# One reduce over two double banks for the maxima, and a ring of three banks for the scores, in the first attention stage

**Profile.** The page is one execution under the profiler, slowest core; times in us unless marked ns, Lnnn a source line. Parts: engine busy times, 40 slices in busy tenths (PEclk is TensorE's granted clock), DMA queues, the critical chain, the costliest instruction groups (busy, mean ns, idle before and its releaser), DMA issues. The chain is left out here.

```text
span 451.0 us, 8749 instructions; the slowest of 8 cores (441.6 to 451.0 us)
## 1 busy us (share of the span) xinstructions
PE 414.1 (92%) x3236; PEld 291.8 (65%) x3236; DVE 310.3 (69%) x712; ACT 262.1 (58%) x488; POOL 134.8 (30%) x192
## 2 busy tenths in 40 slices
PE   8999899999999999884999998899979998879995
PEld 8438355545445554333788887689757987658984
DVE  5474367989999999105565665777988565998544
ACT  3563367777777778883443532364557852489522
POOL 4549722460730300002500000200657200973010
PEclk9995579999999999996799999699979999999999
DMA  4322440532622300003951000000000000000000
GB/s 105 102 49 60 81 88 13 135 73 56 128 56 47 72 5 1 3 0 100 272 162 32 1 2 0 1 1 1 1 1 0 1 2 1 1 1 0 1 2 23
DMA packets 19163, 19.01 MB, mean 42 GB/s; under 512 B 11159, under 2 KB 16328, under 8 KB 19122
## 3 DMA queue, kind: packets, MB, share of 16 engines
q1 hardware_dynamic: 15410, 12.06, 10.2%
q0 software_dynamic: 3712, 6.41, 6.9%
HBM read 11.84 MB, written 0.79 MB: 28 GB/s over the span
## 5 line engine op out<-in xcount | busy, mean ns | idle before, releaser
L910 DVE TENSOR_REDUCE a1m_maxima<-a1m_side 128x1 f32<-128x512 f32 (+1 forms) x208 | 126.7, 666 | 27.8 <-PE a1m_side L678 27.2
L852 ACT ACTIVATE a1m_probs<-a1m_score 128x1024 f32<-128x1024 f32 (+1 forms) x104 | 106.3, 1024 | 29.3 <-PE a1m_score L741 28.6
L678 PE MATMUL a1m_side<-a_k,a_q 64*128 64x512 f32 (+1 forms) x256 | 77.4, 427 | 0.1
L741 PE MATMUL a1m_score<-a_q,a_k 64*128 64x256 f32 (+1 forms) x416 | 73.1, 312 | 0.9 <-DMA a_q<-a1m_shift_rows 0.9
L678 PEld LDWEIGHTS a1m_side<-a_k,a_q 64*128 64x128 f32 x256 | 39.9, 194 | 43.5 <-issue 20.7
L772 PE MATMUL a1m_o<-a1m_probs,a_v 128*9 128x256 f32 (+1 forms) x832 | 64.8, 384 | 2.8 <-ACT a1m_oT L859 1.5
L741 PEld LDWEIGHTS a1m_score<-a_q,a_k 64*128 64x128 f32 (+1 forms) x416 | 46.8, 183 | 8.9 <-issue 7.1
L2031 ACT ACTIVATE arena<-e_score,e_bias_s,e_inverse_s 128x128 f32<-128x128 f32 (+1 forms) x64 | 30.1, 489 | 6.7 <-DVE e_bias_s L2173 6.5
L341 POOL DMA_DIRECT2D a_k<-a_k_hi x28 | 14.3, 519 | 63.0 <-ACT a1m_shift_rows L827 58.3
L1746 POOL TENSOR_TENSOR e_inverse_s<-e_norms_s,t_minus_half 128x8 f32<-128x8 f32 x16 | 26.6, 1666 | 14.6 <-DVE e_norms_s L2149 14.1
L1741 POOL TENSOR_TENSOR e_rstd_s<-e_var_s,t_minus_half 128x2 f32<-128x2 f32 x8 | 5.6, 701 | 78.7 <-DVE e_var_s L2063 78.6
(11 more groups left out here) (316 smaller groups left out, 876.3 us busy)
## 6 DMA issues: line engine op xcount, KB each, us to landing
arena<-in_L_ffn_W_dram POOLq DMA_DIRECT2D x16, 128.0 KB, 4.2
m_wqkv<-in_L_ffn_wqkv_dram SPq DMA_DIRECT2D x2, 768.0 KB
a_k<-a_k_hi SPq DMA_DIRECT2D x28, 50.0 KB
a_k<-a_k_hi POOLq DMA_DIRECT2D x28, 50.0 KB, 2.4
a_k<-a_k_lo POOLq DMA_DIRECT2D x28, 50.0 KB, 3.3
a_k<-a_k_lo SPq DMA_DIRECT2D x28, 50.0 KB
m_w<-in_L_ffn_W_dram SPq DMA_DIRECT2D x1, 1364.0 KB, 8.0
a_ctx<-in_ctx_dram SPq DMA_DIRECT2D x2, 576.0 KB
```

The costliest lines, as they stand in the source:

```text
L678: mm = pe.matmul(side[bank][:, j * width:(j + 1) * width], q4[b][rows, h0 // 2 + p, qt * P:(qt + 1) * P], k4[n % SLOTS][rows, p, at:at + w ...
L741: return pe.matmul(score_ps[step % 2][0:n, cols], k4[g % SLOTS][rows, p, t * P:t * P + n], q4[b][rows, h0 // 2 + p, :], start=True, stop=True)
L852: act.activation(probs[step % NPB][0:n, :], score_ps[step % 2][0:n, :], ACT.Exp, scale=float(HD1) ** -0.5).then_inc(probs_done, 1)
L910: dve.tensor_reduce(to, from_, X, ALU.max).then_inc(max_done, 1)
```

**Timings so far.**

| | us |
|---|---|
| time, median of 3 runs | 456.34 (450.35 to 456.61) |
| the profiled execution's own time | 452.85 |
| its span, slowest core (7) | 451.0 (cores 441.6 to 451.0) |
| PE / DVE / ACT / POOL busy | 414.1 / 310.3 / 262.1 / 134.8 |
| reduces of the maxima, all (208) | 126.7 |
| exponentials, all (104) | 106.3 |

**Computes.**

```python
def _L0_xattn_ref(x, y, wq, bq, wk, bk, wv, bv, wo, bo):
    # H, D = 16, 8; x: normed tokens (256 a batch entry), y: 1601 x 96 context
    q = (x @ wq + bq).reshape(B, Sq, H, D).transpose(0, 2, 1, 3)
    k = (y @ wk + bk).reshape(B, -1, H, D).transpose(0, 2, 1, 3)
    v = (y @ wv + bv).reshape(B, -1, H, D).transpose(0, 2, 1, 3)
    scores = jnp.einsum('bhqd,bhkd->bhqk', q, k) / jnp.sqrt(D)
    attn = jax.nn.softmax(scores, axis=-1)
    out = jnp.einsum('bhqk,bhkd->bhqd', attn, v)
    return out.transpose(0, 2, 1, 3).reshape(B, Sq, E) @ wo + bo

x = x + jnp.tanh(g_xattn[0]) * _L0_xattn_ref(_layernorm(x), ctx_768, ...)
```

**Modification.** A maxima unit takes two neighbouring side banks, one per head, and one VectorE instruction reduces both. There are two such double banks. The scores, and all units but N and W (the turned outputs and the output projection), draw single banks from a ring of three. The scores of a step take two ring banks, one per head parity, and the exponential is issued as two instructions of 512 columns, each released by its own half. The TensorE products of a unit and a step alternate between upper and lower rows. The weights, the values and the order of the list of units stay.

```diff
--- before.py
+++ after.py
@@ -490,9 +490,10 @@
         o_rows = s.sb("o_rows", [P, TB, D])
         o_cols = s.sb("o_cols", [P, S])
 
-        score_ps = [s.ps(f"score{i}", [P, QH * S]) for i in range(2)]
+
+        side = [s.ps(f"side{i}", [P, 2 * BANK]) for i in range(2)]
+        ring = [s.ps(f"score{i}", [P, BANK]) for i in range(3)]
         o_ps = s.ps("o", [P, BANK])
-        side = [s.ps(f"side{i}", [P, BANK]) for i in range(3)]
 
         sem = s.sem
         spare_full, o_cleared, v9_done = sem("spare_full"), sem("o_cleared"), sem("v9_done")
@@ -508,14 +509,14 @@
         VALUE_STEPS = NGRP * KT
         first_tiles = [u[1:] for u in stream if u[0] == "G"]
 
-        def reader(u, i=0):
+        def reader(u):
 
             what, n, c = u
             if what == "G":
                 return first_k_done, first_tiles.index((n, c)) + 1
             return {"H": (first_q_done, c + 1), "Q": (q_done, 1),
                     "T": (ctxT_done, KCH * n + c + 1), "K": (klo_done, KCH * n + c + 1), "V": (v9_done, KCH * n + c + 1),
-                    "M": (max_done, 2 * (UNITS_PER_GROUP * n + c) + i + 1), "F": (shift_done, n + 1), "N": (o_normed, n + 1),
+                    "M": (max_done, UNITS_PER_GROUP * n + c + 1), "F": (shift_done, n + 1), "N": (o_normed, n + 1),
                     "W": ((ocols_done, y_done)[c % 2], n + 1)}[what]
 
         def top_unit(c):
@@ -523,25 +524,34 @@
             return (c // (TB * (KCH - 1)), c % TB, c // TB % (KCH - 1)) if c < UNITS_PER_GROUP - 1 else None
 
 
-        banks = side + [score_ps[i][:, j * BANK:(j + 1) * BANK] for i in range(2) for j in range(2)]
+        banks = [pair[:, j * BANK:(j + 1) * BANK] for pair in side for j in range(2)] + [bank[:] for bank in ring]
+        PAIRED = 2 * len(side)
+        FIRST = (0, 1)
         first_scores = stream.index(("scores", 0, 0))
 
         def walk():
 
-            use, early, fill, bank_of = 0, 0, 0, {}
+
+            use, turn, fill, bank_of = 0, 0, 0, {}
             for i, u in enumerate(stream):
-                if u[0] in ("scores", "values"):
+                if u[0] == "values":
                     yield u, use, None
+                elif u[0] == "scores":
+                    yield u, use, [PAIRED + (turn + half) % len(ring) for half in range(2)]
+                    turn += 2
                 elif u[0] in ("Glow", "Klow"):
                     yield u, use, bank_of[(u[0][0], *u[1:])]
-                elif i < first_scores and u[0] != "M":
-                    bank_of[u] = len(side) + early % (len(banks) - len(side))
+                elif u[0] == "M":
+                    fill += fill % 2
+                    yield u, use, fill % PAIRED
+                    fill += 2
+                elif i > first_scores and u[0] in "NW":
+                    yield u, use, fill % PAIRED
+                    fill += 1
+                else:
+                    bank_of[u] = PAIRED + turn % len(ring)
                     yield u, use, bank_of[u]
-                    early += 1
-                else:
-                    bank_of[u] = fill % len(side)
-                    yield u, use, bank_of[u]
-                    fill += 1 + (u[0] == "M")
+                    turn += 1
                 use += u[0] in SPARE
 
         def pv_before(step):
@@ -557,7 +567,7 @@
             if g < SLOTS:
                 eng.wait_ge(a.e["k4_filled"], g)
             else:
-                eng.wait_ge(score_full, KT * (g - SLOTS + 1))
+                eng.wait_ge(score_full, 2 * KT * (g - SLOTS + 1))
             if g == NQ:
                 eng.wait_ge(klo_done, 2 * KCH)
 
@@ -651,33 +661,44 @@
 
                 pe.matmul(to[:, 0:at.stop - at.start], a.minus_ident[:], high, start=False, stop=True, skip_group_check=True).then_inc(low_full, 1)
 
-            def tops(u, bank, i):
+            def tiles_of(u):
+                here = top_unit(u[2])
+                return [(here[0], here[1])] if here else [(p, qt) for qt in range(TB) for p in range(QP)]
+
+            def may_top(u, bank):
 
                 what, n, c = u
-                b, h0 = heads_of(n)
-                here = top_unit(c)
-                tiles = [(here[0], here[1])] if here else [(p, qt) for qt in range(TB) for p in range(QP)]
+                b, here = heads_of(n)[0], top_unit(c)
                 at, width = (BANK * here[2], BANK) if here else (NK - REST_W, REST_W)
-                if i == 0 and n == 0:
-                    pe.wait_ge(first_q_done, tiles[-1][0] + 1)
+                if n == 0:
+                    pe.wait_ge(first_q_done, tiles_of(u)[-1][0] + 1)
                     for p in range(QP):
                         if not here or p == here[0]:
                             pe.wait_ge(first_k_done, first_tiles.index((p, (at + width - 1) // BANK)) + 1)
                             if not here:
                                 pe.wait_ge(first_k_done, first_tiles.index((p, at // BANK)) + 1)
-                elif i == 0 and c == 0:
+                elif c == 0:
                     a.keys_placed(pe, n)
                     if n == 1 or n % NQ == 0:
                         for side_of in a.q4_in[b]:
                             pe.wait_ge(side_of, a.QUERIES_PLACED)
-                if bank in last:
-                    pe.wait_ge(*last[bank])
-                last[bank] = reader(u, i)
+                for half in range(2):
+                    if bank + half in last:
+                        pe.wait_ge(*last[bank + half])
+                    last[bank + half] = reader(u)
+
+            def tops(u, bank, i):
+
+                what, n, c = u
+                b, h0 = heads_of(n)
+                here = top_unit(c)
+                at, width = (BANK * here[2], BANK) if here else (NK - REST_W, REST_W)
                 rows = slice(HALF * i, HALF * i + HALF)
-                for j, (p, qt) in enumerate(tiles):
-                    mm = pe.matmul(side[bank][:, j * width:(j + 1) * width], q4[b][rows, h0 // 2 + p, qt * P:(qt + 1) * P],
+                for j, (p, qt) in enumerate(tiles_of(u)):
+                    mm = pe.matmul(banks[bank + i][:, j * width:(j + 1) * width], q4[b][rows, h0 // 2 + p, qt * P:(qt + 1) * P],
                                    k4[n % SLOTS][rows, p, at:at + width], start=True, stop=True)
-                mm.then_inc(max_full, 1)
+                if i == 1:
+                    mm.then_inc(max_full, 1)
 
             def fill_side(u, to):
                 what, n, c = u
@@ -723,40 +744,37 @@
                         mm = pe.matmul(to[:, t * D:(t + 1) * D], o_cols[:, t * P:(t + 1) * P], wo[:], start=True, stop=True)
                 mm.then_inc(spare_full, 1)
 
-            def may_score(step):
+            def may_score(step, bank, half):
                 g, t = divmod(step, KT)
-                if t == 0:
+                if t == 0 and half == 0:
                     pe.wait_ge(shift_in[g % 2], SHIFT_ROWS_IN * (g // 2 + 1))
-                if step >= 2:
-                    pe.wait_ge(probs_done, step - 1)
-                else:
-                    for bank in range(2):
-                        pe.wait_ge(*last[len(side) + 2 * step + bank])
-
-            def score(step, p, i):
+                if bank in last:
+                    pe.wait_ge(*last[bank])
+                last[bank] = (probs_done, 2 * step + half + 1)
+
+            def score(step, p, i, bank):
                 g, t = divmod(step, KT)
                 b, h0 = heads_of(g)
                 n = keys_of(t)
-                rows, cols = slice(HALF * i, HALF * i + HALF), slice(i * BANK + p * S, i * BANK + (p + 1) * S)
-                return pe.matmul(score_ps[step % 2][0:n, cols], k4[g % SLOTS][rows, p, t * P:t * P + n],
+                rows = slice(HALF * i, HALF * i + HALF)
+                return pe.matmul(banks[bank][0:n, p * S:(p + 1) * S], k4[g % SLOTS][rows, p, t * P:t * P + n],
                                  q4[b][rows, h0 // 2 + p, :], start=True, stop=True)
 
-            def scores(step):
-                may_score(step)
+            def scores(step, to):
+                for half in range(2):
+                    may_score(step, to[half], half)
                 for p in range(QP):
-                    for i in range(2):
-                        mm = score(step, p, i)
-                mm.then_inc(score_full, 1)
-
-            def tops_and_scores(u, bank, step):
-
-                tops(u, bank, 0)
-                may_score(step)
-                score(step, 0, 1)
-                score(step, 1, 1)
-                score(step, 0, 0)
-                tops(u, (bank + 1) % len(side), 1)
-                score(step, 1, 0).then_inc(score_full, 1)
+                    for half in range(2):
+                        mm = score(step, p, FIRST[half], to[half])
+                        if p == QP - 1:
+                            mm.then_inc(score_full, 1)
+
+            def tops_and_scores(u, bank, step, to):
+
+                may_top(u, bank)
+                for i in range(2):
```

(42 more changed lines are left out.)

**Forecast.** It took VectorE and TensorE to share the limit while the maxima run, ScalarE becoming almost as full after the change. 456.3 - 3 + 4 + 2.6 + 1.5 = 461.4, net halved to 458 us, range 449 to 467.

**Outcome.** Run time went up by 1.7%.

| | before | after |
|---|---|---|
| time, median of 20 runs, us | 453.02 | 458.30 |
| ratio after / before (95% interval) | | 1.0174 (1.0144 to 1.0204) |
| span of the cores in the profiled execution, us | 441.6 to 451.0 | 449.7 to 454.8 |
| first exponential starts (median of 8 cores), us | 51.9 | 51.7 |
| from there to the last reduce of the maxima, "stretch of the maxima" | 123.4 | 127.8 |

A forecast was written before the change was run, and what follows sets the result against it.

The forecast's parts named there:

- The joint reduce: VectorE in stage one: one reduce of 1024 columns takes about 1.16 us, where two of 512 take 1.24.
- Stalls at the ends of groups and the fourth side bank: Stage one, ends of groups: of 7 us of VectorE saved, only stalls there can gain; 3 us back, with the fourth side bank.
- Two half exponentials: ScalarE: two halves take about 1.18 us against 1.025, 0.155 more for each of 104 steps, 16 us.
- The loop: Steps with maxima: second half's scores wait for the previous step's first exponential; 1.265 us instead of 1.22, 4 us over 87.
- The last 17 steps: Steps without maxima at the end: ScalarE sets the pace, 17 x 0.155 = 2.6 us lost.
- Units moved to the ring: Shift, value and key units put next scores behind both exponentials; 1.5 us, with three banks for the first keys.
- Half of the loss hides in stalls that exist already: Whole sum: steps average 1.40 us against 1.22, so much loss may hide in stalls; net halved, 461.4 to 458.
- The other side: Stage one: VectorE's ends of groups set the average step; 7 us and 3 us of stalls return, 447; over 2% faster 0.08.

**Why the prediction was right in direction and short in size.**

The prediction said 458 us; the kernel took 458.3 at the median of 20 runs. That the two numbers agree is luck. The prediction reached 458 from three runs of before with a median of 456.34, and so it forecast a loss of 1.7 us. Before, over 20 runs, took 453.02: the start was 3.3 us too high, and the loss was larger than forecast by about as much (5.3 us between the medians) or more (1.74% or 7.9 us by the ratio, 8.0 us in stage one by the traces). The direction and the kind of cause (a loop between the exponentials and the scores) were right, the size was not.

**The main cause.** The scores of a step may not start until the first exponential of the step before has freed its bank in the ring of three; the code holds all four products back for it, not only the two that need this bank. That closes a loop of 0.595 us for a half exponential, 0.115 us until the score weights load, and 0.60 us until the next exponential starts: 1.31 us a step, against 1.22 before with the maxima and 1.09 without them. In the last steps, without maxima, this is shown by taking it apart. From the last reduce to the last exponential the kernel took 19.8 us before, 21.1 with the exponential split and four banks kept, 23.2 with the split and the ring of three, and 23.5 in the changed kernel. Of 3.7 us lost there, 1.3 come with the split and 2.1 with the ring; the rest is that the last reduce starts one step earlier in the changed kernel, as the last 15 steps by themselves took 16.8, 17.5, 19.6 and 19.6 us. Over the whole of the exponentials, first to last, the four kernels took 143.2, 143.6, 149.0 and 151.2 us: the ring of three, added to the split, makes 5.4 of the 8.0 us (4.7 of 7.8 on cores that had TensorE's lower clock for 3.4 to 5.3 us of it).

**Where the maxima run, two causes don't add.** From the first exponential to the last reduce of the maxima the kernel took 123.4 us before and 127.8 after. With the split and the ring of three it took 125.9. With the split, the products strictly upper and lower in turn, and four banks, it took 127.8 (first to last exponential 148.9). The first brings the commonest step to 1.31 us, the second to 1.30 and 1.21 in turn. With the old interleave put back into the changed kernel the ratio to before stayed at 1.0173, since the ring still held the step at 1.31. So undoing the order gives nothing back while the ring stays; with the exponential split and both undone, first to last exponential took 143.6 us, 0.4 over before, where the changed kernel is 8.0 over. The strict order costs 1.5 us there with a whole exponential and 5.3 with a split one (127.8 against 122.5). The trace shows what goes with it: with split and strict order the values start 0.05 us behind the second exponential in 86% of the steps of 1.19 to 1.33 us, and wait for it (6.8 us in 36 waits on one core); with the order alone or the split alone no such step does. The loop through this wait is two steps long, 2.52 us or 1.26 a step; in the kernel before, where 69% of the steps stand at it, it is 1.22. That it makes the 5.3 us was read from the trace and not tried. What makes the changed kernel 2.2 us longer, first to last exponential, than the ring and the split alone (151.2 against 149.0) stays open between the order, the paired side banks and the units moved to the ring.

Step by step:

- *The joint reduce takes about 1.16 us of VectorE instead of 1.24.* It fits: 1.226 us alone, where one of 512 columns took 0.681 alone and 0.61 back to back, so by an estimate 0.61 + (1.226 - 0.681) = 1.16 between starts; the closest two on each core started 1.13 us apart. The Trainium skill, "VectorE: DVE Perf Modes", section on the TRN2 errata, has 120 + FD cycles at 0.96 GHz for reads of PSUM, by an estimate 0.658 us for 512 columns and 1.192 for 1024; the trace agrees within 0.04 us.
- *Stalls at the ends of groups and the fourth side bank give 3 us back.* Nothing came back from the reduce: two reduces put back into the changed kernel left it at 1.0154 of before, the same within the intervals, and the stretch of the maxima at 128.0 us. Once the loop took 1.31 us a step, VectorE, busy for 102.7 of 120 us, was not the limit. The fourth side bank was not tried by itself.
- *Two half exponentials cost ScalarE 0.155 us more a step, 16 us in all.* Too high: a half takes 0.595 us, but two in a row end after 1.09, and busy time rose from 106.3 to 113.1 us, 0.065 a step. The error was to take durations that stand alone for spacings; neighbours overlap by about 0.1 us. The Trainium skill, the same section, gives ScalarE 172 + FD cycles at 1.2 GHz for reads of PSUM, by an estimate 0.57 us for 512; the trace has 0.595 for one alone, and adding 0.57 twice would have misled in the same way.
- *The loop makes a step of 1.265 us instead of 1.22, 4 us over 87 steps.* The right loop, under-sized: 1.31. The prediction held back only the second half of a step's scores; the code holds back all four products, and in the trace their load follows 0.11 us behind the first exponential in 84% of the steps of 1.19 to 1.33 us. The 4 us came out near the measured 4.4 by two errors that cancel: the step grew by 0.09, not by 0.045, but only about 50 of the 85 steps had taken 1.22 us before, and 50 x 0.09 = 4.5.
- *The last 17 steps lose 2.6 us because ScalarE sets the pace.* They lose 3.7, and ScalarE doesn't set the pace: it idles 0.22 us before each pair of exponentials. The bank does.
- *Units moved to the ring, and three banks instead of four for the first keys, cost 1.5 us.* Nothing ahead of the first exponential: it starts at 51.7 us, 51.9 before. What the units moved to the ring cost later was not tried by itself.
- *Half of the loss hides in stalls that exist already.* This is the step that cost most. The sum was 5.1 us, the measured loss 7.9. Half of 5.1 would have given 458.9; the 458 that was put down leaves a third, 1.7. The stalls stayed and the longer quiet steps came on top: a quarter of the steps on the three cores looked at are above about 1.6 us before and 1.65 after. Beside this, the 3 us of stalls that were to come back did not.

The other side that the prediction named, VectorE's ends of groups setting the pace and a time of 447 us, did not happen. The kernel before with the split alone was timed at 0.9936 of before, but its stage one is 0.4 us longer, so the traces show no gain that the split makes.

**What to carry to other kernels.**

Count for each buffer how far back its last reader stands, in work of that reader: taking two banks a step from four, each is reused two steps on; taking two from three, the second half of a step needs what the first half of the step before has just used, and then the producer runs inside the consumer's loop. Look also where the code waits: a wait for two buffers ahead of the first product makes the later of them hold everything. Where the same gap stands in every step and no engine is full, follow the first instruction behind it to what freed its buffer, and add up that loop from starts, not from durations. The Trainium skill, "Perfetto Trace Analysis", section on the optimization strategy, says of the same gap repeating that it "can mean there isn't enough SBUF/PSUM for the next tile to be allocated"; the trace agrees: in the tail TensorE's loads of the scores' weights idle 0.73 us for an exponential in step after step. And when two limits lie close together, undoing one shows little: build the pairs from the kernel before as well as from the one after.

**What was not expected of the hardware.**

- Two exponentials in a row of 512 columns from PSUM overlap: 0.595 us each, 1.09 us for both, and four of them 2.08 us where two of 1024 took 2.01. Splitting one in two costs some 0.04 us when nothing comes between.
- Products of 64 rows issued strictly upper and lower in turn took 0.67 us in some steps, as the old interleave, and 0.73 in others, both with the scores' weights loading 0.11 us behind those of the maxima; with that load held back to 0.30 us, the same products took 0.76.
- What waits for the end of an exponential starts at two distances: the weights of the scores 0.11 us behind it in the changed kernel, the weights of the values 0.05 us behind it in the kernel before with split and strict order.
